# Attention in single-row-tile pieces, with a closed-form double norm, stacked keys of three chunks, and the chunk work three steps sooner

**Profiler page.** How to read it: one execution, slowest core, us unless ns; L and a number is a source line. 1 busy time by engine, 2 the same in 40 slices (tenths; PEclk the granted TensorE clock), 3 DMA queues, 4 the chain that set the end, 5 groups by cost and what they waited for, 6 DMA issues and landing times. The chain is left out here.

```text
span 496.6 us, 12557 instructions
## 1 busy us (share of the span) xinstructions
PE 423.4 (85%) x4859; PEld 311.9 (63%) x4859; DVE 282.6 (57%) x1109; ACT 200.9 (40%) x441; POOL 165.6 (33%) x222
## 2 busy tenths in 40 slices
PE   0998599999898877787788789787997898999995
PEld 0846599996563234445445566454685466999973
DVE  6552255553776778467766767604474643565634
ACT  1221245454110045445455567575532333545430
POOL 4147133334152472063226410103441471333330
PEclk9999799999999898897799999898998999999999
DMA  9997760000915023021002200000000014000024
GB/s 245 160 310 225 218 186 28 22 28 28 222 34 155 14 69 108 4 77 46 25 4 78 68 5 5 4 4 2 1 2 0 26 50 129 22 23 28 21 83 114
DMA packets 42858, 35.68 MB, mean 72 GB/s; under 512 B 4752, under 2 KB 37392, under 8 KB 42704
## 3 DMA queue, kind: packets, MB, share of 16 engines
q1 hardware_dynamic: 40080, 29.42, 23.7%
q0 software_dynamic: 2432, 5.00, 3.1%
q10 hardware_dynamic: 288, 0.47, 0.3%
HBM read 17.34 MB, written 11.05 MB: 57 GB/s over the span
## 5 line engine op out<-in xcount | busy, mean ns | idle before, releaser
L637 PE MATMUL m_bank<-m_xsT,m_expert_up 128*128 128x128 f32 x704 | 86.5, 277 | 0.0
L1100 DVE CUSTOM_DVE_ANT_0 att_shared_sg<-att_scores,masks 128x188 bf16<-128x188 f32 (+1 forms) x256 | 73.9, 345 | 21.9 <-PE att_scores L1220 19.0
L1006 ACT ACTIVATE att_shared_aT<-att_turned 128x512 f32<-128x512 f32 (+1 forms) x128 | 67.8, 583 | 40.5 <-PE att_turned L1255 40.1
L637 PEld LDWEIGHTS m_bank<-m_xsT,m_expert_up 128*128 128x128 f32 x704 | 83.1, 194 | 0.0
L170 POOL DMA_INDIRECT m_results<-expert_results,row_of_slot x44 | 42.2, 958 | 79.7 <-ACT expert_results L381 76.9
L529 DVE TENSOR_TENSOR m_aT<-m_bank,m_sg 128x512 f32<-128x512 f32 x44 | 30.4, 691 | 61.6 <-ACT m_sg L392 61.6
L647 PE MATMUL m_bank<-m_expert_down,m_aT 128*128 128x128 f32 x352 | 46.7, 276 | 1.0 <-DVE m_aT L529 1.0
L1272 PE MATMUL att_out<-att_shared_aT,att_v_ones 128*16 128x128 f32 x992 | 43.6, 296 | 3.5 <-issue 1.3
L647 PEld LDWEIGHTS m_bank<-m_expert_down,m_aT 128*128 128x128 f32 x352 | 42.8, 192 | 1.4 <-DVE m_aT L529 1.4
L328 POOL DMA_INDIRECT m_sorted_rows<-h_rows,m_put_at x32 | 31.1, 972 | 36.6 <-DVE m_put_at L482 27.4
L362 ACT ACTIVATE m_xsT<-m_bank 128x128 f32<-128x128 f32 x44 | 12.2, 277 | 66.3 <-PE m_bank L626 66.3
(11 more groups left out here) (169 smaller groups left out, 723.0 us busy)
## 6 DMA issues: line engine op xcount, KB each, us to landing
att_k_stack<-att_split SPq DMA_DIRECT2D x24, 128.0 KB, 2.5
att_q_stack<-att_split SPq DMA_DIRECT2D x24, 128.0 KB, 2.5
m_sorted_rows<-m_xs SPq DMA_DIRECT2D x2, 1419.0 KB, 18.4
m_xs<-m_sorted_rows SPq DMA_DIRECT2D x4, 516.0 KB, 5.4
m_results<-zeros SPq DMA_DIRECT2D x2, 1024.0 KB, 8.9
z_rows<-m_results SPq DMA_DIRECT2D x8, 256.0 KB, 4.0
Wg<-L_ffn_Wg SPq DMA_DIRECT2D x1, 1792.0 KB, 22.1
Wu<-L_ffn_Wu SPq DMA_DIRECT2D x1, 1792.0 KB, 18.4
```

The source lines that it names most:

```text
L637: last = pe.matmul(bank_of[i % 2][:, P * c:P * c + P], wup[:, i % 2, k, P * c:P * c + P], xsT[:, i % 2, :], start=True, stop=True)
L1006: act.activation(dst, src, ACT.Exp).then_inc(s_exp, 1)
L1100: dve.tensor_tensor_reduce(junk[:, n % 4, keys], pS[bank % 3][:, i, keys], table, 1.0, -3e38, ALU.add, ALU.max, mx[:, t % 4, col:col + 1]) ...
```

**Old kernel.**

| | before |
|---|---|
| median of 3 runs | 500.87 us (499.05 to 501.02) |
| the profiled execution's own time | 498.4 us |
| its span in the profile | 496.6 us |
| PE busy | 423.4 us (85%) |
| DVE busy | 282.6 us (57%) |
| ACT busy | 200.9 us (40%) |
| POOL busy | 165.6 us (33%) |

**Computes.**

```python
x = L0_attn_x                                   # 2048 rows of 128
x = x + 0.5 * ffn(_layernorm(x), ...)           # router: the best of 8 experts, and a shared expert
x = x + attn_block(_layernorm(x), ...)
x = x + 0.5 * ffn(_layernorm(x), ...)

def _block(x, ...):                             # x is already normalised once
    h = _layernorm(x, norm1_w, norm1_b)
    Q, K, V = proj(wq), proj(wk), proj(wv)      # 16 heads of 8
    Q = Q * cos + _rotate_half(Q) * sin
    K = K * cos + _rotate_half(K) * sin
    scores = einsum('bhtd,bhsd->bhts', Q, K) / scale + mask   # window of 125, causal
    attn_out = softmax(scores) @ V
    x = x + (attn_out @ wo.T) * ls1
    h2 = _layernorm(x, norm2_w, norm2_b)
    f = gelu(h2 @ w1.T + b1) @ w2.T + b2
    return x + f * ls2
```

**Patch.**

- The sum of the two inputs of the attention (`comb`) is made on GpSimd for chunks 2 and 3, a chunk at a time; before, on VectorE by row tiles.
- The second of the two norms is no longer measured. With v the variance of x, the rows z need (v + eps)^-0.5, and h = (x - mean) * ((1 + eps) * v + eps^2)^-0.5 is taken from x directly. One power of 128x8 on GpSimd gives both factors.
- z (before VectorE) and the rows h2 of the second norm are made by ScalarE, with a scale and a shift that GpSimd works out.
- Statistics, normalised rows and h2 are single events for each row tile, with places of their own in the order.
- The keys' stack has three chunks (`RING`) in place of two, and the places of turning, projecting, splitting and stacking of chunks 1 to 3 move ahead.
- The rotary tables of chunks 2 and 3 are loaded by events of their own.
- Ahead of the loop, two steps of the shared expert on TensorE move behind the projections of chunk 0, and VectorE's share of them moves with them.

```diff
 LAG = 16
...
 MAX_AT, V_AT = 10.5, 14.0
 OUT_AT = (2.4, 4.4, 6.4)
-NORM2_AT = (6.5, 9.5, 12.5)
-NORM_AT = ((-3, -2, -1), (-15, -14, -10), (-14, -4, -1), (-14, -2, 0))
-TURN_AT = (0, -4, 1.0, 2.5)
-PROJ_AT = ((6, 7, 14, 15), (-1, 1.5, 9, 10), (6, 7, 14, 14), (6, 7, 14, 15))
-SPLIT_AT = ((9.2, 16.4, 0), (4.7, 12.2, 2), (9.2, 17.2, 0), (9.2, 17.2, 0))
+STAT2_AT, NORM2_AT, H2_AT, TURN2_AT = 8.5, 9, (13, 15, 17, 19), 20.5
+COMB_AT = (None, None, -13.1, -16.1)
+STAT_AT = (None, None, (-11, -11, -9, -9), (-13, -13, -9, -9))
+NORM_AT = (-3, -15, -8.5, -7)
+H_AT = ((-2,) * 4, (-14,) * 4, (-5, -5, -3, -3), (-5, -5, -3, -3))
+Z_AT = ((1,) * 4, (-8,) * 4, (5, 7, 9, 11), (5, 7, 9, 11))
+TURN_AT = (0, -4, -2, -2)
+PROJ_AT = ((6, 7, 14, 15), (-1, 1.5, 6, 7), (2, 4, 10, 12), (2, 4, 10, 12))
+SPLIT_AT = (((9.2,) * 5, (16.4,) * 5), ((4.7, 5.7, 6.7, 7.7, 8.7), (9.7, 10.7, 11.7, 12.7, 13.7)),
+            ((5.7,) * 4 + (11.1,), (13.7,) * 4 + (19.1,)), ((5.7,) * 4 + (11.1,), (13.7,) * 4 + (19.1,)))
+ROTARY_AT = {0: -2, 1: 21}
 PRODUCTS = 6
 SPARE = (PRODUCTS, PRODUCTS + 1)
 MAX_ROWS = slice(HD * (HD - 3) + PRODUCTS, ROWS, HD)
...
         if t % CH == CH - 1 and t < NT - 1:
             c = t // CH
-            for s in range(2):
-                ev.append((done + NORM2_AT[s], 3, ("norm", c, 3 + s)))
-            ev.append((done + NORM2_AT[2], 3, ("turn2", c)))
+            ev.append((done + NORM2_AT, 3, ("norm2", c)))
+            for n in range(CH):
+                ev.append((done + H2_AT[n], 3, ("h2", CH * c + n)))
+            ev.append((done + TURN2_AT, 3, ("turn2", c)))
+        if t // CH < NCH - 1:
+            ev.append((done + STAT2_AT, 3, ("stat2", t)))
     for c in range(NCH):
         base = UNIT * SPT * CH * (c - 1)
-        for s in range(3):
-            ev.append((base + NORM_AT[c][s], 3, ("norm", c, s)))
-        ev.append((base + TURN_AT[c], 3, ("turn", c)))
+        if COMB_AT[c] is not None:
+            ev.append((base + COMB_AT[c], 3, ("comb", c)))
+            for n in range(CH):
+                ev.append((base + STAT_AT[c][n], 3, ("stat", CH * c + n)))
+        ev.append((base + NORM_AT[c], 3, ("norm", c)))
+        for n in range(CH):
+            ev.append((base + H_AT[c][n], 3, ("hrow", CH * c + n)))
+            ev.append((base + Z_AT[c][n], 3, ("zrow", CH * c + n)))
+        inside = 1.5 if c >= 2 else 3
+        ev.append((base + TURN_AT[c], inside, ("turn", c)))
         for s, at in enumerate(PROJ_AT[c]):
-            ev.append((base + at, 3, ("proj", c, s)))
+            ev.append((base + at, inside, ("proj", c, s)))
         for which in range(2):
-            at, pace = SPLIT_AT[c][which], SPLIT_AT[c][2]
-            for i in range(5):
-                ev.append((base + at + pace * i, 3, ("split", c, which, i)))
-            ready = base + at + 5 * pace + 1
-            free = base + LAG + 1 + UNIT * SPT * which
+            for i, at in enumerate(SPLIT_AT[c][which]):
+                ev.append((base + at, 3, ("split", c, which, i)))
+            ready = base + SPLIT_AT[c][which][4] + 2
+            free = base + LAG + 1 if which == 0 and c >= 2 else ready
             ev.append((max(ready, free) if c else base + 27 - 0.1 * which, 3, ("stack", c, which)))
+        if c in ROTARY_AT:
+            ev.append((ROTARY_AT[c], 3, ("rotary", c + 2)))
     ev.sort(key=lambda e: e[:2])
     return [e[2] for e in ev]
...
-                if c >= 2 and which == 1:
+                if c >= RING and which == 1:
                     for r in range(2):
-                        sp.wait_ge(s_T[r], 2 * SPT * (CH * (c - 1) + 1))
-                to = qs[:, c % 2, :, :] if which == 0 else ks[:, :, c % 2, :]
+                        sp.wait_ge(s_T[r], 2 * SPT * (CH * (c - RING + 1) + 1))
+                to = qs[:, c % 2, :, :] if which == 0 else ks[:, :, c % RING, :]
...
         @block.gpsimd
         def _(pool):
             ch = Chain(pool, s_p)
-            norms = [0]
-            def norm(c, s):
-                if s in (2, 4):
-                    return
-                norms[0] += 1
-                pool.wait_ge(s_var, norms[0])
-                pool.tensor_tensor(rstd[:, CH * c:CH * c + CH], mv[:, CH * c:CH * c + CH, 1],
-                                   C.c[:, Consts.HALF:Consts.HALF + CH], ALU.pow).then_inc(s_rstd, 1)
+            def shifts(to, c, scale):
+                ch.link(pool.tensor_tensor(minus_mean[:, :], mv[:, CH * c:CH * c + CH, 0], minus_one[:, :], ALU.mult))
+                ch.link(pool.tensor_tensor(to[:, CH * c:CH * c + CH], minus_mean[:, :], scale, ALU.mult))
+            def norm(c):
+                pool.wait_ge(s_var, nth_norm["norm", c])
+                ch.link(pool.tensor_tensor(both_rstd[:, c, :, :], both_var[:, c, :, :], minus_half[:, :, :], ALU.pow))
+                pool.sem_inc(s_rstd, 1)
+                shifts(shift, c, both_rstd[:, c, 0, :])
+                pool.sem_inc(s_shift, 1)
+            def norm2(c):
+                pool.wait_ge(s_var, nth_norm["norm2", c])
+                ch.link(pool.tensor_tensor(rstd2[:, CH * c:CH * c + CH], mv[:, CH * c:CH * c + CH, 1],
+                                           minus_half[:, 0, :], ALU.pow))
+                shifts(shift2, c, rstd2[:, CH * c:CH * c + CH])
+                pool.sem_inc(s_shift, 1)
+            def comb(c):
+                pool.wait_ge(C.gathered["m1"][c], 16)
+                pool.wait_ge(shared.added, c - BACK + 1)
+                rows = slice(CH * c, CH * c + CH)
+                ch.link(pool.tensor_tensor(z[:, rows, :], z[:, rows, :],
+                                           C.prob[:, rows].unsqueeze(2).to_broadcast([P, CH, D]), ALU.mult))
+                pool.tensor_tensor(x_sb[:, rows, :], x_sb[:, rows, :], z[:, rows, :], ALU.add).then_inc(s_chunk, 1)
...
-            for k in range(shared.steps - 1):
+            def zrow(t):
+                c, n = divmod(t, CH)
+                act.wait_ge(s_shift, nth_norm["norm", c])
+                act.activation(z[:, t, :], x_sb[:, t, :], ACT.Identity, scale=both_rstd[:, c, 0, n:n + 1],
+                               bias=shift[:, t:t + 1]).then_inc(s_z, 1)
+            def h2(t):
+                act.wait_ge(s_shift, nth_norm["norm2", t // CH])
+                act.activation(h[:, t, :], z[:, t, :], ACT.Identity, scale=rstd2[:, t:t + 1],
+                               bias=shift2[:, t:t + 1]).then_inc(s_h2, 1)
...
+            stats_at = {}
+            def stat(t):
+                c = t // CH
+                dve.wait_ge(s_chunk, c - BACK + 1)
+                stats_at["norm", c] = ch.mark(dve.bn_stats(stats[:, t, :], x_sb[:, t, :]))
+            def stat2(t):
+                dve.wait_ge(s_free, job["out", t, 2] + 1)
+                stats_at["norm2", t // CH] = ch.mark(dve.bn_stats(stats[:, t, :], z[:, t, :]))
+            def aggregate(c, which):
+                dve.wait_ge(s_v, stats_at[which, c])
+                for t in range(CH * c, CH * c + CH):
                     last = dve.bn_aggr(mv[:, t, :], stats[:, t, :])
                 ch.link(last)
...
+            def norm(c):
+                rows = slice(CH * c, CH * c + CH)
+                if c < BACK:
+                    dve.wait_ge(C.gathered["m1"][c], 16)
+                    for t in range(CH * c, CH * c + CH):
+                        last = dve.scalar_tensor_tensor(x_sb[:, t, :], z[:, t, :], C.prob[:, t:t + 1], x_sb[:, t, :],
+                                                        ALU.mult, ALU.add)
+                    ch.link(last)
+                    for t in range(CH * c, CH * c + CH):
+                        stats_at["norm", c] = ch.mark(dve.bn_stats(stats[:, t, :], x_sb[:, t, :]))
+                aggregate(c, "norm")
+                dve.tensor_scalar(both_var[:, c, 0, :], mv[:, rows, 1], EPS, None, ALU.add)
+                dve.tensor_scalar(both_var[:, c, 1, :], mv[:, rows, 1], 1.0 + EPS, EPS * EPS, ALU.mult, ALU.add
+                                  ).then_inc(s_var, 1)
+            def hrow(t):
+                c, n = divmod(t, CH)
+                dve.wait_ge(s_rstd, c + 1)
+                dve.tensor_scalar(h[:, t, :], x_sb[:, t, :], mv[:, t, 0:1], both_rstd[:, c, 1, n:n + 1],
+                                  ALU.subtract, ALU.mult).then_inc(s_h, 1)
+            def norm2(c):
+                aggregate(c, "norm2")
+                rows = slice(CH * c, CH * c + CH)
+                dve.tensor_scalar(mv[:, rows, 1], mv[:, rows, 1], EPS, None, ALU.add).then_inc(s_var, 1)
...
                     dve.wait_ge(s_full, job[("out", t, 2)] + 1)
+                    dve.wait_ge(s_z, t + 1)
...
-            norm(0, 0)
-            norm(0, 1)
+            norm(0)
+            for t in range(CH):
+                hrow(t)
             shared.dve_mult(dve, 4)
             shared.dve_add(dve, 0)
-            norm(0, 2)
             shared.dve_mult(dve, 5)
+            rest = early[early.index(("hrow", CH - 1)) + 1:]
+            roped = rest.index(("proj", 0, 3)) + 1
```

(85 more changed lines are left out.)

**After the run.** The kernel now needs 3.2% less time.

The changed kernel takes 483.28 us (median of 4 runs, 481.45 to 483.85) against 499.96 us (495.78 to 501.02) for the kernel before in the same session: a ratio of 0.9675, 95% interval 0.9612 to 0.9739, or 16.7 us less. The profiled execution has a span of 479.6 us (496.6 before). Where a run lay over 1.5% above the fastest of its kernel (the slower state that some executions show), the ratios leave it out.

What follows compares the result with a forecast made beforehand. The prediction took attention as bound by TensorE while no chunk is prepared, and by TensorE's waits while one is. From 500.87 us, -8.5 us in the attention and +2 us ahead of the loop gave 494.4 us, within 486.5 to 501.5 us.

Steps and rivals of the forecast that it cites:

- Waits on GpSimd: In the main part, transposes of the maxima waited 8.5 us for GpSimd, which had splits ahead of them.
- VectorE's work: In the main part, 10 us and more of norm work leave VectorE; the rest is cut into single rows between scores.
- the 14.0 us of named waits: TensorE's waits in the attention: scores 5.5 us for VectorE's maxima, maxima's transposes 8.5 us for GpSimd; 6 us counted as gone.
- the clock and the softer start of each chunk: In the attention, a further gain of 2.5 us beside the waits, within the -8.5 us term.
- The start: Ahead of the loop, two expert steps now follow the projections, so the filler matmuls start and end later: +2 us.
- The way to the slower side: GpSimd's added work holds up chunk tiles' maxima, its 8.5 us waits grow by half: 507 us; slower by over 0.5%: 0.15.

**Why the prediction was wrong in size and half wrong in cause.**

The forecast was 494.4 us, faster by 6.5 us, and the measured gain was 16.7 us, so the time lay under the range of 486.5 to 501.5 us. Point by point:

- **The main cause.** In the kernel before, the power of the second norm stood ahead of the split of a tile's maxima (into bf16 parts, which TensorE then transposes) in GpSimd's list, three times in the loop. GpSimd takes its list in order, the power waited for a variance that comes late, and so the finished maxima waited too, TensorE behind them. The change sets the power later in the order, behind the split. Of the 20.4 us by which the loop became shorter, 13.9 us lie around these three powers. Undoing this order in the changed kernel, with VectorE's statistics moved along, took 498.1 us in place of 483.3 us; making it alone, by one constant (6.5 to 7.5) in the kernel before, gave 494.0 us in place of 501.2 us; and one unit of that order, with the rows of the second norm made in blocks by VectorE, was 497.2 against 486.7 us. The Trainium skill states that GpSimd's queue is a strict FIFO ("PSUM — Partial Sum Buffer", section "Engine vs sequencer instructions"), and the traces agree: GpSimd sat idle for 3.92 us ahead of one of these powers, with the maxima ready behind it.
- **Waits on GpSimd: right row, wrong reason.** The forecast named the 8.5 us that the transposes of the maxima waited for GpSimd and put them down to splits of queries and keys ahead of them. Three waits of 2.92, 2.68 and 2.67 us make up 8.3 of them, and in each it was the power, which itself waited 3.9 to 10.4 us for its variance; the last split of queries or keys had ended that long before or longer.
- **VectorE's work: right count, wrong lever.** The 10 us and more that leave VectorE in the loop were measured as 10.8 us. But giving the rows of the second norm back to VectorE one at a time cost 1.4 us, within the noise, and giving the first norm of chunks 2 and 3 back, in a kernel that had the second in blocks, saved 4.1 us.
- **The sum's term that failed** is "of the 14.0 us of named waits I count 6 as gone, and 2.5 us for the clock and the softer start of each chunk": -8.5 us. The loop became 20.4 us shorter, 11.6 us by less idle time of TensorE and 8.8 us by shorter matmuls at the same count, the granted clock rising from 0.89 to 0.95. Of the named waits 8.4 us went (14.0 to 5.6), and 3.2 us of other idle time. The clock is the larger miss: behind each of the three waits it was 0.50 to 0.57 in the mean for about 4 us, and this second price was set, from no row, at less than a third of what it was.
- **The start: right in kind, too small.** Moving two steps of the shared expert behind the projections was to cost 2 us ahead of the loop. The first maxima came 3.15 us later, and with the old order put back alone the kernel took 479.5 us, 3.8 us less.
- **The places of projections, splits and stacks**, which the forecast did not price apart, are worth 3.9 us: with them put back the kernel took 487.1 us.
- **The way to the slower side** had GpSimd, running in order, hold up the maxima of the chunk tiles. That mechanism is real: with the power, it was the state of the kernel before, and with the combination of chunk 3 it costs the changed kernel one wait of 2.38 us. It didn't decide the outcome, as three such waits went and this one came.

The single effects do not add up to 16.7 us (14.8 for the order, 3.9 for the places, -3.8 for the start): the same idle time and clock are shared between them, and in the kernel before the order alone gave 7.2 us, as the scores then waited for VectorE's blocks (10.8 us in place of 5.5). For the 3.9 and the 3.8 us, the interval of the ratio overlaps with the changed kernel's; the traces bear both out, as the first scores come 4.6 us sooner with the old start, and the loop is 4.8 us longer with the old places. What made the loop 6.4 us shorter between steps 16 and 28 (of 64) stays open: there it took 37.1 us before and 30.8 after, and still 31.3 with the old places and 28.5 with both norms put back on VectorE in blocks. What the three stacked chunks, the closed form and the separate rotary loads are worth by themselves was not tried.

**What to carry to other kernels.**

Where an engine walks one list in order, ask of every instruction that waits long what stands behind it, and whether that was ready: a wait put down to an engine is not work of that engine, so look at what it did in the time just before. Move the late waiter behind the early one before moving work to other engines; here the place of one power was worth 7 to 15 us, and the change of engine for its rows 1.4 us, within the noise. And price a stall of TensorE with the slow matmuls behind it, not by its idle time alone.

**What the runs showed of the hardware that was not expected.**

- A wait of TensorE of 2.7 to 2.9 us was followed by matmuls at half clock: the same 16 matmuls took 0.63 us ahead of it and 1.05 us behind it. The 4 us behind such a wait had a granted clock of 0.50 in the kernel before (240 to 244 us, TensorE busy for all 4 us) and in the changed kernel with the power put ahead of the split (280 to 284 us, 3.90 of 4 us busy). Ahead of the loop too, a group of 32 matmul records took 5.47 us behind an idle time of 2.71 us, and 3.73 us where there was none; the granted clock was 0.67 to 0.69 in the mean over the slow group.
- GpSimd's power took 1.01 to 1.02 us for 128x4 and 1.65 to 1.67 us for 128x8; its multiplies of 128x4 took 0.20 us.
